# Two attention layers and two expert layers: GpSimd's order in the heads, and when the last experts ask for data

## The diff under test

In the heads, `norm1` of the batch before now comes ahead of `normalised` and `dispatch` in GpSimd's program. In the last experts, the load of rows and of weights into a slot waits for single signals, each as early as the last reader of the slot allows, instead of for `yr`; expert numbers and offsets are read before the waits. `bx` is made in `ahead`, one unit before the unit's statistics, with four buffers instead of two, and the fence behind `pre` is replaced by a signal.

```diff
--- before.py
+++ after.py
@@ -180,7 +180,7 @@
         yr = sb("yr", [P, 2, 2, D])
         yn = sb("yn", [P, 2, 2, D])
         pre = sb("pre", [P, 2, 2, D])
-        bx = sb("bx", [P, 2, 2, D])
+        bx = sb("bx", [P, 4, 2, D])
         nmr = sb("nmr", [P, 2, 2])
         st1 = sb("st1", [P, 2, 6])
         mv1 = sb("mv1", [P, 2, 2, 2])
@@ -1333,12 +1333,12 @@
             for b in range(B):
                 if b + 1 < B:
                     split(b + 1)
+                if b > 0:
+                    norm1(b - 1)
                 if b + 2 < B:
                     normalised(b + 2)
                 if b in (3, 5, 7):
                     dispatch((b - 3) // 2)
-                if b > 0:
-                    norm1(b - 1)
             dispatch(len(ROUNDS) - 2)
             deviation1(B - 1)
             p.wait_ge(F["x1"], B)
@@ -1368,29 +1368,37 @@
                     turn_pieces(n // G + 1)
 
         def second_sp(sp, s):
-            def weights(u):
-                e = sp.value_load(e_of[0:1, u:u + 1], min_val=0, max_val=E1 - 1)
+            def expert(u):
+                return sp.value_load(e_of[0:1, u:u + 1], min_val=0, max_val=E1 - 1)
+
+            def place(u):
+                return sp.value_load(off_of[0:1, u:u + 1], min_val=0, max_val=ROWS1 - PAIR)
+
+            def weights(u, e):
                 sp.dma_start(wx[:, u % NX, :], pack1_in[ds(e, 1), :, :].rearrange("o p w -> (o p) w")
                              ).then_inc(s[f"w{u % NX}"], 16)
 
-            def rows(u):
-                at = sp.value_load(off_of[0:1, u:u + 1], min_val=0, max_val=ROWS1 - PAIR)
+            def rows(u, at):
                 sp.dma_start(rg[:, u % NX, :, :], slots1[ds(at, PAIR), :].rearrange("(t p) w -> p t w", p=P)
                              ).then_inc(s[f"g{u % NX}"], 16)
 
             sp.wait_ge(F["e_of"], 1)
-            weights(0)
+            weights(0, expert(0))
             sp.wait_ge(F["off"], 1)
+            at = place(0)
             sp.wait_ge(F["disp"], 16 * NT)
-            rows(0)
+            rows(0, at)
             for u in range(1, NX):
-                weights(u)
-                rows(u)
+                weights(u, expert(u))
+                rows(u, place(u))
             for u in range(NX, U1):
-                sp.wait_ge(s["yr"], u - NX + 1)
+                e, at = expert(u), place(u)
+                sp.wait_ge(s["pre"], u - NX + 1)
                 sp.wait_ge(s["ids"], u - NX + 1)
-                rows(u)
-                weights(u)
+                sp.wait_ge(s["xT_ps"], u - NX + 1)
+                rows(u, at)
+                sp.wait_ge(s["y_ps"], u - NX + 1)
+                weights(u, e)
             for slot in range(NX):
                 sp.wait_ge(s[f"s{slot}"], 32 * ((U1 - slot + NX - 1) // NX))
 
@@ -1474,17 +1482,19 @@
 
                 v.wait_ge(s[f"g{u % NX}"], 16 * (u // NX + 1))
                 v.wait_ge(s[f"w{u % NX}"], 16 * (u // NX + 1))
-                lines["vector"](nc.vector.tensor_tensor(pre[:, u % 2, :, :], rg[:, u % NX, :, 0:D],
-                                                        wx[:, u % NX, WP - D:WP].unsqueeze(1).broadcast_to([P, 2, D]), ALU.add))
+                nc.vector.tensor_tensor(bx[:, u % 4, :, :], rg[:, u % NX, :, D:2 * D],
+                                        R("b2").unsqueeze(1).broadcast_to([P, 2, D]), ALU.add)
+                nc.vector.tensor_tensor(pre[:, u % 2, :, :], rg[:, u % NX, :, 0:D],
+                                        wx[:, u % NX, WP - D:WP].unsqueeze(1).broadcast_to([P, 2, D]), ALU.add
+                                        ).then_inc(s["pre"], 1)
 
             def statistics(u):
                 v.wait_ge(s["y_ps"], u + 1)
                 if u >= 2:
                     v.wait_ge(s["yo"], u - 1)
+                v.wait_ge(s["pre"], u + 1)
                 nc.vector.tensor_tensor(yr[:, u % 2, :, :], bank3(4 * (u % 2) + 3, 2, D), pre[:, u % 2, :, :],
-                                        ALU.add)
-                nc.vector.tensor_tensor(bx[:, u % 2, :, :], rg[:, u % NX, :, D:2 * D],
-                                        R("b2").unsqueeze(1).broadcast_to([P, 2, D]), ALU.add).then_inc(s["yr"], 1)
+                                        ALU.add).then_inc(s["yr"], 1)
                 v.wait_ge(s["yr"], u + 1)
                 for t in range(2):
                     ins = nc.vector.bn_stats(st1[:, t, :], yr[:, u % 2, t, :])
@@ -1506,7 +1516,7 @@
                                                         R("g2").unsqueeze(1).broadcast_to([P, 2, D]), ALU.mult))
                 if u >= NX:
                     v.wait_ge(s[f"s{u % NX}"], 32 * (u // NX))
-                nc.vector.tensor_tensor(yo[:, u % NX, :, :], yn[:, u % 2, :, :], bx[:, u % 2, :, :], ALU.add
+                nc.vector.tensor_tensor(yo[:, u % NX, :, :], yn[:, u % 2, :, :], bx[:, u % 4, :, :], ALU.add
                                         ).then_inc(s["yo"], 1)
 
             ahead(0)
```

## The program it belongs to

```python
x = _layer_norm(src + attn, ln1_g, ln1_b)
keys = (x @ router_w + router_b)[..., 0]
expert_idx = jnp.remainder(jnp.floor(keys).astype(jnp.int32), N_EXPERTS)
ff_out = jnp.zeros_like(x)
for e in range(N_EXPERTS):
    h = jax.nn.relu(x @ W1[e] + b1[e])
    y = h @ W2[e] + b2[e]
    ff_out = ff_out + jnp.where((expert_idx == e)[..., None], y, 0.0)
return _layer_norm(x + ff_out, ln2_g, ln2_b)
...
x = x + _L1_ffn_ref(_layernorm(x, axis=-1), ...)
```

## Baseline

| what | value |
|---|---|
| median of 3 runs | 833.59 us (833.42 to 836.03) |
| the profiled execution's own time | 834.74 us |
| its span | 832.9 us |
| PE busy | 695.4 us (83%) |
| DVE busy | 583.5 us (70%) |
| ACT busy | 491.5 us (59%) |
| POOL busy | 389.5 us (47%) |
| PE L1409, first product of the last experts, idle before | 4.5 us, 3.1 of it for weights (DMA shared<-experts) |
| POOL L1325, dispatch, x32 | 31.6 us busy |
| POOL L1540, output scatter, x38 | 41.8 us busy |

### Its profile

One profiled execution on the slowest core, in us unless ns is written; L12 is line 12 of the kernel. 1 busy time (PEld: TensorE's weight loads), 2 busy tenths in 40 slices (PEclk: granted clock), 3 DMA queues, 4 the chain that ended last, 5 costly groups with the idle time before them and its releaser, 6 DMA issues.

```text
span 832.9 us, 15733 instructions
## 1 busy us (share of the span) xinstructions
PE 695.4 (83%) x5688; PEld 417.1 (50%) x5688; DVE 583.5 (70%) x1338; ACT 491.5 (59%) x1071; POOL 389.5 (47%) x419
## 2 busy tenths in 40 slices
PE   4999887399659999699999999898989898089980
PEld 2766666299626777333434343333324233078870
DVE  3568777133245764889999999799989992437772
ACT  1544543133115656179898979788888887056650
POOL 4455776600168746240434328260736151217774
PEclk9999998599959999779999999899999999589995
DMA  4899000168311002003030305020412020268850
GB/s 166 335 422 392 14 23 23 40 182 236 107 33 28 14 8 51 7 14 64 21 59 17 62 8 116 14 64 15 98 31 59 25 53 27 66 210 231 235 160 21
DMA packets 82157, 78.11 MB, mean 94 GB/s; under 512 B 54805, under 2 KB 72334, under 8 KB 79648
## 3 DMA queue, kind: packets, MB, share of 16 engines
q1 hardware_dynamic: 76992, 66.22, 27.8%
q0 software_dynamic: 4800, 9.82, 4.0%
q10 hardware_dynamic: 288, 1.06, 0.4%
HBM read 33.95 MB, written 31.68 MB: 79 GB/s over the span
## 4 chain that ended last, share of the span: by engine, by line
PE 42%; DVE 26%; issue 12%; POOL 11%; ACT 5%; DMA 3%; POOLq 0%; SPq 0%; ACTq 0%; DVEq 0%
DVE qrows L1116 18%; PE psum L366 6%; PE psum L982 5%; PE psum L389 5%; PE psum L802 4%; PE psum L814 3%; PE psum L968 3%; ACT shared L1069 2%; POOL out L1540 2%; PE psum L376 2%; POOL slots L1325 2%; PE psum L1005 2%; PE psum L321 1%; PE psum L353 1%; PE psum L327 1%
## 5 line engine op out<-in xcount | busy, mean ns | idle before, releaser
L1116 DVE TENSOR_REDUCE qrows<-psum 128x2 f16<-128x1024 f32 x256 | 296.4, 1221 | 13.4 <-PE psum L957 12.3
L1069 ACT ACTIVATE shared<-psum 128x512 f32<-128x512 f32 x512 | 269.0, 602 | 48.0 <-PE psum L968 44.9
L982 PE MATMUL psum<-shared,vh 128*32 128x256 f32 x2048 | 165.2, 403 | 0.0
L968 PE MATMUL psum<-qs,ks 32*128 32x512 f16 x512 | 144.6, 396 | 8.6 <-ACT shared L1069 7.2
L957 PE MATMUL psum<-ks,qs 32*128 32x512 f16 x512 | 103.6, 405 | 11.9 <-DVE qrows L1116 10.9
L968 PEld LDWEIGHTS psum<-qs,ks 32*128 32x128 f16 x512 | 41.6, 91 | 117.4 <-ACT shared L1069 75.7
L483 ACT ACTIVATE pr<-psum,nmax 128x512 f32<-128x512 f32 x64 | 44.0, 687 | 83.4 <-DVE nmax L583 82.1
L1287 POOL TENSOR_TENSOR qT<-qT,r_all 128x512 f32<-128x512 f32 x7 | 8.9, 1272 | 149.3 <-ACT qT L1075 149.3
L389 PEld LDWEIGHTS psum<-vv,pr 128*128 128x128 f32 x512 | 64.3, 192 | 16.3 <-issue 14.4
L982 PEld LDWEIGHTS psum<-shared,vh 128*32 128x32 f32 x2048 | 43.3, 110 | 56.2 <-issue 40.7
L389 PE MATMUL psum<-vv,pr 128*128 128x128 f32 x512 | 68.8, 278 | 0.0
(11 more groups left out here) (231 smaller groups left out, 1249.5 us busy)
## 6 DMA issues: line engine op xcount, KB each, us to landing
shared<-experts SPq DMA_DIRECT2D x35, 578.0 KB, 4.6
slots<-rg SPq DMA_DIRECT2D x17, 1040.0 KB, 26.8
rg<-slots SPq DMA_DIRECT2D x19, 260.0 KB, 3.2
x_rows<-x SPq DMA_DIRECT2D x8, 256.0 KB, 2.8
slots<-rg SPq DMA_DIRECT2D x2, 1024.0 KB, 6.3
rg<-slots SPq DMA_DIRECT2D x16, 128.0 KB, 2.5
expert_rows<-yo SPq DMA_DIRECT2D x16, 128.0 KB, 4.3
slots<-x_rows,slot_all POOLq DMA_INDIRECT x64, 2.2
```

The source lines that it names most:

```text
L968: nc.tensor.matmul(x, ks[rows, n // G % 2, n % G, c, :], qs2[rows, n % 2, :], start=True, stop=True).then_inc(s["t_full"], 1)
L982: ins = nc.tensor.matmul(MIX[32 * j:32 * j + 32, part], vh[:, n // G % 2, at:at + 32], ptm[:, m % 4, j, part], start=(n % 2 == 0 and c == ...
L1069: ins = nc.scalar.activation(ptm[:, m % 4, k % 4, :], x, ACT.Exp, scale=SCALE_H)
L1116: return nc.vector.tensor_reduce(qrows[:, n // G % 2, n % G, t, 32 * j + 24:32 * j + 57:32], pair, AX, ALU.max, negate=True)
```

## Timing with the edit

Faster: a run takes 0.95% less time than it did.

The changed kernel took 826.62 us (median of 4 runs, 823.93 to 828.53) against 834.02 us of the kernel before (4 runs): ratio 0.9905, 95% interval 0.9877 to 0.9933. That is 7.9 us less by the ratio, where 4.4 us had been forecast.

What follows compares the result with a forecast made beforehand. The prediction took VectorE as the heads' limit and VectorE and GpSimd taking turns as setting the last experts; 1.4 + 0.3 + 0.5 + 2.2 = 4.4 us gave 829.2 us, range 826.5 to 831.8.

Steps and rivals of the forecast that it cites:

- VectorE is the limit there and loses nearly as much behind them; I count 2.2 us: Heads: normalising first removes ScalarE's two waits, 3.1 us, for GpSimd's product; VectorE, the limit, gains 2.2 us.
- The unit of the last experts: Last experts, about 17 units: each goes from 4.14 to 4.08 us or a little less, giving 1.0 to 1.9 us.
- The shifted copy: Last experts: moved to the unit's head, costs about 0.34 us there; sum to statistics falls from 0.79 to 0.45 us.
- the fence behind the first addition: Last experts, VectorE: this wait goes, estimated to save 0.10 us per unit.
- the added wait before the sum: Last experts: one more wait before the sum of output rows costs perhaps 0.04 us per unit.
- The last unit: End of the last experts: the final unit has no copy and saves 0.3 us more.
- The load of the first rows: Start of the last experts: reading its address ahead takes about 0.5 us of the 0.8 us behind the last dispatched row.
- The earlier requests: Last experts: asking for rows and weights sooner gives little by itself; TensorE waits only 3.1 us for weights.
- The way to a slower kernel: Last experts: earlier requests crowd transfers and output's scatter, later waits absorb the heads' gain: 836 us; chance of slower 0.04.

## Looking back

### Why the prediction had the direction right and the size wrong

**The main cause.** The kernel got faster because ScalarE no longer waits for GpSimd in the heads. Before, in two batches, GpSimd had eight dispatches of 1.28 us ahead of the product for the router; ScalarE waited 1.69 and 1.42 us for it, TensorE stood still behind ScalarE for 2.32 and 2.15 us, its granted clock fell, and VectorE, which sets the pace of the heads, had nothing to do (2.74 us in one wait). With GpSimd's new order alone the kernel took 827.93 us against 834.59 us (ratio 0.9907). With the old order and ScalarE's sums moved two steps later instead, so that the wait vanished in another way, it took 827.59 us (0.9916). The whole change gave 0.9905. Each ratio is uncertain by about 0.003, or 2.5 us, so the times don't resolve what the last experts add; that part stands on the traces.

**The step that failed: "VectorE is the limit there and loses nearly as much behind them; I count 2.2 us".** The mechanism was right and its price was not. The two batches lost 3.82 and 2.75 us, 6.6 us together, against waits of 3.1 us. Two things were left out of the count. First, TensorE stood still for longer than ScalarE waited, 2.32 and 2.15 us or 4.5 us together, because ScalarE's four sums of 1.2 us stood between its wait and the next exponential. Where nothing was waited for, after the change, TensorE stood still for 0.32 us at the first of these places. Second, the granted clock, for which the prediction put down nothing: behind the first stop it was 0.50 over 5 us, the level of 1.2 GHz; a group of eight products took 1.08 us instead of 0.64 us, and VectorE was busy 3.01 of 5.00 us. The Trainium skill (TensorE: Matmul & The Clock Gate, Part 1) states that the array's clock falls to half when TensorE has been idle; the trace agrees, with 0.50 behind the stop of 2.32 us.

How much is the clock's can be estimated from batch 4, in which ScalarE never waits for GpSimd: it took 44.17 us with the clock at 1.00 over 20 us, 44.72 us with 0.91 and 45.68 us with 0.83, so 0.5 and 1.5 us more. The two batches with the waits had 0.83 and 0.91. That gives about 2.0 us of the 6.6 us to the clock and leaves about 4.6 us to the stops of 4.5 us. By the kernel with the sums one step later, whose stop of 1.18 us left the profiled clock at 1.00 and cost 0.82 us, some 0.3 us less than its length, the clock's part is nearer 2.7 us. Either way the stops themselves are the larger part.

After the change the two batches that follow were 0.55 and 0.70 us longer than before. The clock was 0.91 there after the change and 1.00 before. If that belongs to the change, 5.3 us are left of the 6.6 us; it was so in every profiled kernel without the waits, but only one execution of each was profiled, and whether it always is stays open. With the heads' new order alone the timed gain was 7.8 us (5.2 to 10.3). So at least 5 us stand where 2.2 us had been put down: this one term is most of what was missing.

**The unit of the last experts: size wrong, and the reason in its parts right.** The forecast was 4.08 us instead of 4.14 us; measured 4.00 us. The shifted copy was held to cost 0.34 us in its new place, and cost 0.34 or 0.35 us; the time from the sum to the statistics, where it had stood, went from 0.79 to 0.46 us: the move in itself brought nothing. The saving lies in the fence behind the first addition, put down as 0.10 us and measured as 0.13 us (0.47 to 0.33 or 0.34 us), while the added wait before the sum, put down as 0.04 us, cost nothing: the way from the last addition of a unit to the next sum is 0.52 us against 0.54 us. Neither 0.10 nor 0.04 us had been read from a row. With the fence put back the unit was 4.12 us. The last unit, held to save 0.3 us more, went from 3.66 to 3.32 us. The stage from the first sum on became 2.4 us shorter (92.67 to 90.31 us), forecast 1.7 us.

**The load of the first rows.** Reading the address ahead was to bring 0.5 us of 0.8 us; it brought 0.66 us (0.82 to 0.16 us).

**The earlier requests: right.** They were held to bring little by themselves. The changed kernel with the requests put back took 826.53 us against 826.62 us. The times settle this only to within some 3 us; in the traces the stage from the first sum on took 90.4 and 90.3 us. TensorE waited again for weights, 2.2 us in four places, inside a slack that VectorE's unit leaves. The way to a slower kernel, transfers crowding each other, didn't come about.

**What isn't the change's.** The profiled executions differ by 10.8 us, the ratio by 7.9 us. Of the 10.8 us, 0.94 us (to batch 2) and 1.48 us (the last batch) lie where neither the order of waits nor the work changed. In the first of these the clock was 0.83 before and 1.00 after; the kernel with the heads' order alone, which has no wait of ScalarE, also shows 0.83 there and 45.03 us, and the kernel with the sums two steps later, which has the old order, shows 44.17 us. In the last batch TensorE's final products took 3.4 us before, at a clock of 0.50, and 2.0 us after; with the heads' order alone that batch took 30.34 us, and the changed kernel with only the fence put back took 33.59 us. Both parts appear in some traces and not in others, whichever order the kernel has.

### What to carry to other kernels

When an engine with a queue of its own holds up another, price the wait by what stops behind it, not by its own length: read how long the next engine stands still (here 2.32 us behind a wait of 1.69 us), then look at the granted clock in the stretches behind the stop and at the product's duration there, and add the slow products to the bill. Put the short step that someone waits for ahead of a long row of dispatches, or, if that is easier, let the waiter come a little later; both gave the same here. In a loop set by one engine, count the waits between its own instructions before moving work around within it, since moved work keeps its price.

### What the runs showed of the hardware that wasn't expected

- A batch with a stop of TensorE of 2.32 us had a granted clock of 0.83 over 20 us and lost 3.82 us in a stage that VectorE sets; one with a stop of 1.18 us kept 1.00 in the profiled execution and lost 0.82 us. A clock of 0.83 over 20 us without such a stop cost a batch 1.5 us.
- A fall isn't tied to the stop alone. The same stop of 1.79 us behind VectorE, in the same batch, went with 1.00 in the kernel before, and with 0.83 in the kernel with the heads' new order alone. Behind the stop of 2.15 us TensorE first worked at 1.00 for more than 1 us (613.93 to past 615 us), and the clock fell only then.
- The falls come and go where the work is the same: at 480 to 490 us the clock was 0.83 or 1.00 in kernels with identical work there, which is worth 0.9 us.
- A wait of VectorE for its own addition of 128x256 f32, with an independent addition of the same kind behind it, costs 0.12 us (0.45 us from start to start instead of 0.33). The Trainium skill (VectorE: DVE Perf Modes, The DRAIN you can't avoid) measured a chain of copies that took the same time with a semaphore after each as with one at the end, and concludes that the semaphore costs nothing extra there; here the measurement is another, and it decides.
